# Relative attention in units of four row groups, one head each, with the stored rows of four heads side by side

### What does this kernel compute?

```python
idx = jnp.arange(2 * L - 1) - (L - 1) + MAX_LEN
r = (rel_pos_emb[idx] @ Wr).reshape(2 * L - 1, NUM_HEADS, DEPTH).transpose(1, 0, 2)
AC = jnp.einsum('bhld,bhmd->bhlm', q + u_bias[None, :, None, :], k)
BD = jnp.einsum('bhld,hrd->bhlr', q + v_bias[None, :, None, :], r)
score = (AC + _rel_shift(BD)) / jnp.sqrt(jnp.float32(DEPTH))
attn = jax.nn.softmax(score, axis=-1)
out = jnp.einsum('bhlm,bhmd->bhld', attn, v)
return out.transpose(0, 2, 1, 3).reshape(B, L, D_MODEL) @ Wo + bo
```

### Which lines change?

The two attention stages that shared a function are separated; the causal one already had a function of its own and isn't altered. In the relative one:

- A unit is now one hq and all four row groups. Scores and table products are issued as two halves, each score, table product, score, table product on four different row groups (`RAW_ORDER`).
- The four scores of a unit go to four banks, half filled, and are released in two halves. Two banks serve table products alone. The transposed probabilities have one bank instead of two, and that bank also takes projections, turned outputs and the turning back. Before the first scores, six banks rotate.
- `raw` and `rel` hold the four heads innermost, so engines write and read them in steps of four elements. Of each block of 32 rows only 288 of 384 columns are stored, in four transfers; the fetch reads one contiguous run per row.
- VectorE's addition is split in two, its table copy comes first in its step, and the maxima come last. Scores run five units behind the table products instead of six. The queries' projections are in two steps, as are the keys'.

```diff
+def relative_attention(core):
...
-    SCORES, SIDE, TURN, WEIGHED, BACK = 0, 2, 4, 6, 7
-    AHEAD, RAW, REL, W3 = 6, 3, 8, 384
...
+    src = core.h
+    SCORES, SIDE, TURN, WEIGHED = 0, 4, 6, 7
+    AHEAD, RAW, REL, W3 = 5, 4, 8, 384
+    units = [(b, t, hq) for b in range(BATCH) for t in range(2) for hq in range(4)]
+    N, PER = len(units), len(units) // BATCH
+    last_of = {(b, t): PER * b + 4 * t + 3 for b in range(BATCH) for t in range(2)}
+    FIRST = -AHEAD - 2
+    XL, WL = 2, 3
+    RAW_ORDER = (2, 3, 0, 1)
...
+        side[b * PER - AHEAD - 2] += [("q", b, 0)]
+        side[b * PER - AHEAD - 1] += [("q", b, 1)]
+        side[b * PER - 4] += [("k", b, 0)]
+        side[b * PER - 3] += [("k", b, 1)]
+        side[b * PER - 2] += [("v", b, 0)]
...
+            side[last_of[b, t] + WL + 1] += [("back", b, t)]
             side[last_of[b, t] + WL + 2] += [("turn", b, t)]
         side[last_of[b, 1] + WL + 3] += [("out", b, 0)]
+    order, bank_at, earlier, last_in = [], {}, {}, {}
+    def place(task, bank):
+        order.append(task)
+        bank_at[task], earlier[task], last_in[bank] = bank, last_in.get(bank), task
+    for n in range(FIRST, N + 8):
+        products = [task for task in side[n] if task[0] == "r"]
+        others = [task for task in side[n] if task[0] != "r"]
+        if n == 0:
+            last_early = [last_in[bank] for bank in range(SIDE)]
+        if n < 0:
+            for task in products + others:
+                place(task, len(order) % 6)
+            continue
+        for i in range(2):
+            for task in products[2 * i:2 * i + 2]:
+                place(task, SIDE + task[2] % 2)
+            if 0 <= n - XL < N:
+                place(("probs", n - XL, i), TURN)
+        for task in others:
+            place(task, TURN)
 
     def side_bank(task):
+        return bank_at[task]
+    def on_vector(u):
+        return (1, 3) if u < AHEAD else (1,)
+    def raw_count(u, j):
+        mine = j in on_vector(u)
+        return sum((i in on_vector(v)) == mine for v in range(u + 1) for i in range(4) if v < u or i <= j)
...
             if kind == "r":
-                return (sem("raw_act"), 3 * i + j + 1) if j < 3 else (sem("raw_dve"), i + 1)
...
+        raw = st.sb("raw", [P, RAW, W3, 4])
+        rel = st.sb("rel", [P, REL, LEN, 4])
...
+                row = ROW * RAW_ORDER[j]
+                pe.matmul(psum[:, side_bank(("r", u, j)), 0:W3], qv[row:row + ROW, b % 2, hq, cols(t, P)],
+                          rS[row:row + ROW, hq, P - P * t:P - P * t + W3], start=True,
+                          stop=True).then_inc(sem("product"), 1)
+            def scores_free(n, c):
+                b = units[n][0]
                 if n >= 1:
-                    pe.wait_ge(sem("centred" if causal else "added"), n)
...
+                    pe.wait_ge(sem("added"), 2 * (n - 1) + c + 1)
+                if n == 0 and c == 0:
+                    for task in last_early:
+                        pe.wait_ge(*freed(task))
+                if n % PER == 0 and c == 0:
                     pe.wait_ge(sem("q_kept"), 2 * b + 2)
...
+                    pe.wait_ge(sem("k_kept"), 2 * b + 2)
 
             def score(n, c, e):
...
-                return pe.matmul(psum[:, SCORES + e, cols(c, keys)], qu[r, b % 2, hqs[c], cols(t, P)],
...
+                b, t, hq = units[n]
+                row = ROW * (2 * c + e)
+                return pe.matmul(psum[:, SCORES + 2 * c + e, 0:LEN], qu[row:row + ROW, b % 2, hq, cols(t, P)],
+                                 kS[row:row + ROW, b % 2, hq, :], start=True, stop=True, skip_group_check=True)
+            def products(n, u, c):
+                s_on, r_on = 0 <= n < N, 0 <= u < N
+                if s_on:
+                    scores_free(n, c)
+                for e in range(2):
+                    if s_on:
+                        mm = score(n, c, e)
+                    if r_on:
+                        relative(u, 2 * c + e)
+                if s_on:
+                    mm.then_inc(sem("scores"), 1)
 
             def turn_probs(n, i):
                 pe.wait_ge(sem("centred"), n + 1)
...
+                bank_free(("probs", n, i))
                 for j in range(4):
-                    mm = pe.transpose(psum[:, TURN + i, cols(j, P)], sp[:, n % 3, i, cols(j, P)], ident[:, :])
+                    mm = pe.transpose(psum[:, TURN, cols(j, P)], sp[:, n % 3, i, cols(j, P)], ident[:, :])
                 mm.then_inc(sem("probs_turned"), 1)
 
             def weigh(n):
...
+                b, t, hq = units[n]
                 pe.wait_ge(sem("probs"), 2 * n + 2)
...
+                if n % 4 == 0:
                     pe.wait_ge(sem("v_kept"), b + 1)
                     if 2 * b + t >= 1:
                         pe.wait_ge(sem("oA"), 2 * b + t)
...
+                for s in range(2):
+                    for r in range(4):
+                        c, e = divmod(r, 2)
+                        mm = pe.matmul(psum[ROW * r:ROW * r + ROW, WEIGHED, cols(hq, P)], vp[:, b % 2, s, 4 * hq + r, :],
+                                       prT[:, n % 2, 4 * e + 2 * c + s, :], start=(s == 0), stop=(s == 1),
                                        skip_group_check=True)
...
+                products(n, u, 0)
                 if 0 <= n - XL < N:
                     turn_probs(n - XL, 0)
...
-                    relative(u, 2)
-                    relative(u, 3)
+                products(n, u, 1)
                 if 0 <= n - XL < N:
                     turn_probs(n - XL, 1)
                 if 0 <= n - WL < N:
                     weigh(n - WL)
...
                 row_u, k = row(u)
-                sp_.wait_ge(sem("raw_act"), 3 * u + 3)
...
+                sp_.wait_ge(sem("raw_act"), raw_count(u, 2 if 3 in on_vector(u) else 3))
+                sp_.wait_ge(sem("raw_dve"), raw_count(u, on_vector(u)[-1]))
                 dst = row_u.rearrange("a (p n) -> (a p) n", p=P)
...
+                for i in range(4):
+                    rows, first, size = cols(i, ROW), 4 * (P - ROW - ROW * i), 4 * (LEN + ROW)
+                    sp_.dma_start(dst[rows, 4 * k * W3 + first:4 * k * W3 + first + size],
+                                  raw[rows, u % RAW, :, :].rearrange("p n h -> p (n h)")[:, first:first + size]
+                                  ).then_inc(sem(f"stored{u % RAW}"), 16)
 
             def fetch(u):
                 row_u, k = row(u)
...
+                sp_.wait_ge(sem(f"stored{u % RAW}"), 64 * (u // RAW + 1))
                 if u >= REL:
...
-                skew = row_u[:, P - 1:P - 1 + P * (core.rel_pitch - 1)].rearrange("a (p n) -> (a p) n", p=P)
...
-                              skew[:, 4 * k * W3:4 * (k + 1) * W3].rearrange("p (h n) -> p h n", h=4)[:, :, 0:LEN]
+                    sp_.wait_ge(sem("added"), 2 * (u - REL + 1))
+                skew = row_u[:, 4 * (P - 1):4 * (P - 1) + P * (core.rel_pitch - 4)].rearrange("a (p n) -> (a p) n", p=P)
+                sp_.dma_start(rel[:, u % REL, :, :].rearrange("p n h -> p (n h)"),
+                              skew[:, 4 * k * W3:4 * k * W3 + 4 * LEN]
                               ).then_inc(sem(f"rel{u % REL}"), 16)
...
+                engine.wait_ge(sem(f"stored{u % RAW}"), 64 * (u // RAW))
+            return raw[:, u % RAW, :, RAW_ORDER[j]], psum[:, side_bank(("r", u, j)), 0:W3]
 
         def scalar(act):
             def exps(n, i):
                 act.wait_ge(sem("probs_turned"), 2 * n + i + 1)
                 if n >= 2:
                     act.wait_ge(sem("weighed"), n - 1)
-                act.activation(prT[:, n % 2, 4 * i:4 * i + 4, :], psum[:, TURN + i, :].rearrange("p (j n) -> p j n", j=4),
+                act.activation(prT[:, n % 2, 4 * i:4 * i + 4, :], psum[:, TURN, :].rearrange("p (j n) -> p j n", j=4),
                                ACT.Exp, scale=scale).then_inc(sem("probs"), 1)
...
                 if r_on:
                     relative(u, 0)
-                    relative(u, 1)
                 if 0 <= n - XL < N:
                     exps(n - XL, 0)
                 if r_on:
                     relative(u, 2)
+                    if 3 not in on_vector(u):
+                        relative(u, 3)
                 if 0 <= n - XL < N:
                     exps(n - XL, 1)
                 for b in range(BATCH):
...
-                dve.tensor_tensor(sp[:, n % 3, :, :], psum[:, SCORES:SCORES + 2, :], rel[:, n % REL, :, :],
...
+            def add_relative(n, c):
+                dve.wait_ge(sem("scores"), 2 * n + c + 1)
+                if c == 0:
+                    dve.wait_ge(sem(f"rel{n % REL}"), 16 * (n // REL + 1))
+                    if n >= 3:
+                        dve.wait_ge(sem("probs_turned"), 2 * (n - 2))
+                dve.tensor_tensor(sp[:, n % 3, :, cols(c, LEN)], psum[:, SCORES + 2 * c:SCORES + 2 * c + 2, 0:LEN],
+                                  rel[:, n % REL, :, 2 * c:2 * c + 2].rearrange("p k e -> p e k"), ALU.add).then_inc(sem("added"), 1)
+            def top(n):
```

(164 more changed lines are left out.)

76 lines of the change are left out of this document (10 added, 66 removed).

### Where does the old version spend its time?

How to read it: one execution, slowest core, us unless ns; L and a number is a source line. 1 busy time by engine, 2 the same in 40 slices (tenths; PEclk the granted TensorE clock), 3 DMA queues, 4 the chain that set the end, 5 groups by cost and what they waited for, 6 DMA issues and landing times. The chain is left out here.

```text
span 4043.8 us, 100527 instructions
## 1 busy us (share of the span) xinstructions
PE 3498.1 (87%) x40568; PEld 2060.6 (51%) x40568; DVE 2289.3 (57%) x3850; ACT 1778.8 (44%) x3420; POOL 1516.1 (37%) x2567
## 2 busy tenths in 40 slices
PE   6998777979889799799889889978988988999889
PEld 3443654645545355355545546545654654555534
DVE  4334445747444576477477557747746755456533
ACT  2223222435324465366456446536645643455412
POOL 0000003607200477187277437708726750233200
PEclk8999778989979899999999989989999998799899
DMA  1110001001000111111011111111111100677422
GB/s 59 49 49 33 0 0 30 21 20 25 19 1 1 48 32 29 36 33 32 31 36 33 35 30 33 31 34 33 33 33 32 32 24 23 221 237 228 149 72 67
DMA packets 114579, 198.66 MB, mean 49 GB/s; under 512 B 20080, under 2 KB 77744, under 8 KB 110896
## 3 DMA queue, kind: packets, MB, share of 16 engines
q1 hardware_dynamic: 111184, 190.53, 15.8%
q10 hardware_dynamic: 2928, 1.61, 0.1%
HBM read 89.44 MB, written 51.51 MB: 35 GB/s over the span
## 5 line engine op out<-in xcount | busy, mean ns | idle before, releaser
L1075 PE MATMUL psum<-s_wqkv,s_hT 128*128 128x512 f32 x1344 | 716.8, 624 | 102.6 <-DVE s_hT L1365 88.4
L1318 POOL TENSOR_TENSOR s_cs<-s_cs,s_sn 128x512 f32<-128x512 f32 x448 | 569.2, 1272 | 267.9 <-DVE s_sn L1393 267.9
L1346 POOL TENSOR_TENSOR s_qn<-s_cs,s_rn 128x512 f32<-128x512 f32 x448 | 457.6, 1044 | 0.6
L1388 DVE TENSOR_TENSOR s_cs<-psum,s_tab 128x512 f32<-128x512 f32 x448 | 306.7, 685 | 67.7 <-issue 41.8
L1237 ACT ACTIVATE s_sq<-psum 128x512 f32<-128x512 f32 x448 | 267.5, 597 | 161.9 <-PE psum L1075 160.3
L1313 POOL MEMSET s_kT<- 128x256 f32 (+1 forms) x8 | 2.9, 365 | 836.0 <-POOLq L84 836.0
L1075 PEld LDWEIGHTS psum<-s_wqkv,s_hT 128*128 128x128 f32 x1344 | 215.8, 198 | 185.1 <-DVE s_hT L1365 95.3
L1114 PE MATMUL psum<-s_kT,s_qT 64*32 64x64 f32 (+1 forms) x13312 | 230.9, 232 | 86.2 <-issue 78.4
L1393 DVE TENSOR_TENSOR s_sn<-psum,s_tab 128x512 f32<-128x512 f32 x448 | 305.1, 681 | 0.0
L1398 DVE TENSOR_REDUCE s_ss<-s_sq 128x8 f32<-128x512 f32 x448 | 303.0, 676 | 0.0
L1272 ACT ACTIVATE s_va<-psum 64x256 f32<-64x256 f32 x768 | 288.7, 376 | 14.8 <-PE psum L1075 8.2
(11 more groups left out here) (369 smaller groups left out, 7254.3 us busy)
## 6 DMA issues: line engine op xcount, KB each, us to landing
rel_d<-s_raw SPq DMA_DIRECT2D x64, 768.0 KB, 4.0
s_vb<-s_va SPq DMA_DIRECT2D x576, 65.0 KB, 2.0
s_rel<-rel_d SPq DMA_DIRECT2D x64, 512.0 KB, 5.1
s_cb<-comb_d SPq DMA_DIRECT2D x18, 1024.0 KB, 6.3
s_wqkv<-in_l_wqkv SPq DMA_DIRECT2D x7, 1536.0 KB, 6.5
s_vb<-s_va SPq DMA_DIRECT2D x48, 130.0 KB, 2.3
s_vb<-s_va SPq DMA_DIRECT2D x192, 32.5 KB, 1.8
s_wo<-in_l_wo SPq DMA_DIRECT2D x7, 512.0 KB, 6.9
```

Source lines behind the costliest of these rows:

```text
L1075: pe.matmul(psum[:, bank, :], hT[:, b % 2, cols(t, P)], wqkv[:, cols(kind * G + g, BANK)], start=True, stop=True).then_inc(sem(name), 1)
L1318: pool.tensor_tensor(cs[:, kind, u % 3, :], cs[:, kind, u % 3, :], sn[:, kind, u % 2, :], ALU.add).then_inc(sem(name), 1)
L1346: pool.tensor_tensor(qn[:, kind, u % 2, :].rearrange("p (h d) -> p h d", h=8), cs[:, kind, u % 3, :].rearrange("p (h d) -> p h d", h=8), o ...
L1388: dve.tensor_tensor(cs[:, kind, u % 3, :].rearrange("p (h d) -> p h d", h=8), x, over(tab[:, t, 2 * kind, :], [0, 8], [1, DH]), ALU.mult)
```

### How fast was the old version?

| | before |
|---|---|
| median of 3 runs | 4056.66 us |
| the profiled execution's own time | 4045.62 us |
| its span in the trace | 4043.8 us |
| PE busy over the span | 3498.1 us (87%) |
| DVE / ACT / POOL busy | 2289.3 / 1778.8 / 1516.1 us |
| HBM read / written | 89.44 / 51.51 MB |

### What was predicted before the run?

It took TensorE to bound the stage's steady part, busy 48.23 of 50 us. 45 us from row groups, less some 30 for waits, plus perhaps 5 at the start, gave about 20 us faster: 4035 us, range 3980 to 4085.

### Did it help?

Run time stayed within half a per cent, up by 0.48%.

The changed kernel takes 4078.67 us (median of 20 runs, 4062.27 to 4091.07) against 4057.51 us for the kernel before in as many runs. The ratio is 1.0048 with a 95% interval of 1.003 to 1.0066: slower by half a per cent, about 20 us, where 20 us faster was forecast.

A forecast was written before the change was run, and what follows sets the result against it.

The forecast's parts named there:

- 45 us gained by row groups: Scores and table products on four row groups instead of two: 2.1 to about 1.4 us, 0.7 us per unit.
- some 30 lost to waits: TensorE waiting for exponentials, VectorE's additions and a later table copy takes back some 30 us over the stage.
- 5 gained at the start: Before the first scores, six banks in rotation give perhaps 5 us.
- the strongest way to the other side: VectorE's and ScalarE's four-element-step copies half as long again: unit 6 us, kernel 4090; only chance given, over 1% slower, 0.18.
- The shared bank: One bank for transposed probabilities and projections: second turn waits 0.1 to 0.2 us per unit; other waits 5 per eight, before 2.

### Why was the prediction wrong?

**The main cause.** The table products are copied out of PSUM by writes in steps of four elements (16 bytes). That made ScalarE's copy of 384 columns 888 ns instead of 491 and VectorE's 850 instead of 548, and both stand in TensorE's way. With these writes alone made contiguous, transfers unchanged, the changed kernel took 4033.72 us instead of 4078.67, and a unit 5.35 us instead of 6.17. The same steps put into the kernel before cost it 1.25% (0.82 to 1.69) and took its unit from 5.55 to 6.21 us.

**The step that failed.** The sum had 45 us gained by row groups, some 30 lost to waits and 5 gained at the start, 20 us faster in all. It counted the copies at their old length. Slower stepped copies were named as the strongest way to the other side (a unit of 6 us, the kernel at 4090), with no term in the sum and no chance of their own. Measured, the steps cost 0.82 us per unit by the writes, about 45 us, more than twice the whole forecast gain. The mechanism was stated and its effect on a unit well sized (6 us, measured 6.17). None of the rows read from the kernel before showed a stepped copy at full speed, so nothing in them spoke for leaving the term out. In the Trainium skill, "SBUF — State Buffer", section "Door 1: The DMA port swizzle", a note says that SBUF has lines of 16 bytes and that each access which crosses to a new line pays a penalty; the trace agrees for a step of 16 bytes, with about 1.03 ns more per element for ScalarE's writes ((888 - 491)/384), 0.8 for VectorE's writes and 0.75 for its reads. The same note gives "4 fp32" as how far a step is free; here a step of four was not free, and the measurement decides.

**How the copies hold TensorE up.** ScalarE takes the exponentials out of the shared bank behind its copies. In 300 us of the changed kernel TensorE's matmuls waited 25.5 us for exponentials, with the writes contiguous 1.6. And the second half of a unit's scores and table products needs banks that the copies of the first free: it took mostly 1.34 or 2.03 us, with the writes contiguous 1.04 or 1.73. In the kernel before, where table products alternate between two banks, the weight loads of table products waited 21.3 us for ScalarE's stepped copies and 0.8 for contiguous ones.

**Which of the longer instructions mattered.** The additions with stepped reads became longer by 0.76 us per unit in all, more than VectorE's copy by 0.3. Made contiguous alone they gave nothing: 4087.02 us, a unit of 6.19. With ScalarE's three writes alone made contiguous a unit took 5.72 us. Where the clock was full, that is 0.49 us per unit for ScalarE's three copies, which are 1.2 us longer together, and 0.29 for VectorE's single one, its whole 0.3. The shares come from one order of removal, ScalarE's first.

**Row groups, right in kind and too large.** Four row groups were to bring scores and table products of a unit from 2.1 to 1.4 us. A first half measures 0.86 us; a second half, which waits for copies, is at best 1.01 with contiguous access. That saves 0.2. In the changed kernel it is 1.3 or more, which saves nothing. What was not counted is that the weighing, now with four column groups in rotation instead of two at a time, fell from 1.07 to 0.64 us. Together that is some 0.65, near the 0.7 that was hoped for, by luck. In the Trainium skill, "TensorE: Matmul & The Clock Gate", section "Measured speedup vs the span model", four row tiles of K=32 with 512 columns have a measured speedup of 3.07. The trace comes near it for a first half: 1280 columns in 0.86 us, where the projection before took 1.92 us for 1024 columns on the whole array, so an estimate of 2.4 us in a row and 2.8 times side by side.

**The shared bank, about right.** Waits were to take back about 0.5 us per unit. With contiguous access eight units took 43.3 us at full clock against 45.1 before, 0.2 less per unit, where the shorter work would save 0.65; so about 0.4 goes to waits. In 300 us the weight loads of the work that shares the bank waited 21.6 us for exponentials; before, none did. The bank alone was not tried in another arrangement, so that these waits are all the bank's is inferred from the traces, not shown.

**The start, far too small.** 5 us were given for it. The first centring (GpSimd's first subtraction of the maxima) moved from 47.0 to 30.5 us after the stage's first clearing of a buffer, and with two banks in rotation at the start it came at 49.0 and the kernel took 4100.09 us. Before the first scores nothing else needs the banks, and with only two of them the table products of the start wait in pairs for a copy. With six banks TensorE was also granted half its clock only over the last 5 us before the first centring, with two over the last 33; what each of the two is worth is not separated.

**The balance.** Start 16.5 us gained; arrangement (5.55 to 5.30 us per unit) 16 gained; stepped writes and reads (5.30 to 6.17) 55 lost, of which some 10 are stretches of lower clock in the profiled execution; together 23 lost by the traces, 21 by the medians. Without the steps the kernel took 4025.01 us, 10 under the forecast of 4035: its units gave 16 us where the sum had 15 (45 less 30), by errors that cancel, and its start 19 where the sum had 5. The smaller transfers bought nothing that shows: the DMA share went from 0.70 to 0.66 in 3550 to 3600 us, and the traces show no engine waiting for a transfer from 3500 to 3800 us.

### What carries over to other kernels?

A layout that makes a transfer contiguous can make the engines' access stepped. Price a step of 16 bytes as a longer instruction, 1.5 to 1.8 times here, and ask what waits behind that instruction; the length alone does not say it. Here one copy that frees a bank cost its 0.3 us in full, three copies ahead of exponentials cost 0.49 of 1.2, and additions longer by 0.76 us cost nothing. Put such a price into the sum, even a rough one, rather than beside it. Count the start of a pipelined stage separately: banks that stand unused before the steady part are free there, and rotating them gave 18 us of a stage of 400. Compare units at equal granted clock: over the whole stage VectorE's copy seemed to cost 0.37 us, at full clock 0.29.

### What did the runs show of the hardware that was not expected?

- ScalarE pays more for stepped writes than VectorE: 888 against 491 ns for 128x384 in float32, VectorE 850 against 548. VectorE's stepped reads of SBUF beside a PSUM operand cost 1068 to 1089 against 685 ns for 128x512.
- Weighing with 16 matmul instructions of 128 columns took 0.64 us when successive ones went to four column groups, and 1.07 us when they went to two.
- At the start of the stage TensorE was granted half its clock (1.2 of 2.4 GHz): in the kernel before from 3435.00 to 3491.20 us, busy 9.67 to 10.00 of each 10 us, in the changed one from 3444.00 to 3468.80, busy 8.99 or more of 10. Just as busy, it had the full clock afterwards (10.00 of 10 us at 1.00 from 3501.20 on in the kernel before). What sets it off isn't settled by these runs.
